# First-layer feed-forward batches 2 to 7 enter raw: turned on VectorE, centred weights, inverse variance on the output

### What is the reference?

```python
def _layernorm(x, axis=-1, eps=1e-05):
    m = jnp.mean(x, axis=axis, keepdims=True)
    v = jnp.var(x, axis=axis, keepdims=True)
    return (x - m) / jnp.sqrt(v + eps)

# _L0_ffn_ref: W_fc is 512 x 128, W_proj 128 x 512
h = jnp.square(jax.nn.relu(jnp.einsum('bsd,fd->bsf', x, W_fc)))
y = jnp.einsum('bsf,df->bsd', h, W_proj)
# then 5 steps of a spiking neuron driven by y; the result is the mean number of spikes

# _L0_attn_ref
h = _layer_norm(hidden_states, gamma, beta)
keys = jnp.einsum('bsd,ed->bse', h, Wk) + bk
values = jnp.einsum('bsd,ed->bse', h, Wv) + bv
key_att = jnp.einsum('bsd,ed->bse', keys, Wka) + bka
keys_weight = jnp.exp(key_att / jnp.sqrt(d_model))
keys_weight = keys_weight / jnp.cumsum(keys_weight, axis=1)
return jnp.cumsum(keys_weight * keys, axis=1) * values

# reference
x = x + 0.5 * _L0_ffn_ref(_layernorm(x, axis=-1), W_fc, W_proj)
x = x + _L0_attn_ref(_layernorm(x, axis=-1), ...)
x = x + 0.5 * _L0_ffn_ref(_layernorm(x, axis=-1), W_fc, W_proj)
```

### Which lines change?

For jobs 2 to 7 (first layer, batches 2 to 7) the input isn't normalised before the expansion. Relu followed by a square is homogeneous of degree 2 for positive factors, so the inverse deviation may be put on the output as the inverse variance, and the mean is taken off by weights multiplied with I - 1/128 once. The input is loaded a second time in blocks of 32 x 32 (runs of 32 elements), and a transposition of these blocks on VectorE gives the turned matrix. GpSimd makes the low part and adds the signs of these jobs; VectorE scales `work` in place before the signs, and ScalarE takes the first relu of the next job ahead of the first signs.

```diff
+FIRST_RAW = 2
+BLOCK = 32
+        self.raw = self.layer == "first" and self.batch >= FIRST_RAW
+        if self.raw:
+            self.sign_adds, self.pool_sign_adds = 0, 4
...
         @block.sync
+            def load_blocks(b):
+                for g in range(P // BLOCK):
+                    of = slice(g * BLOCK, (g + 1) * BLOCK)
+                    sp.dma_start(x_blocks[b][of, :, :], x_quads[b][:, :, of]).then_inc(blocks_loaded[b], 16)
...
+            load_blocks(2)
             for b in range(3, NB):
                 sp.dma_start(x_of["first"][b][:], x_tiles[b]).then_inc(x_loaded[b], 16)
+                load_blocks(b)
...
         @block.gpsimd
+            def raw_lo(j):
+                pool.wait_ge(x_turned_made[j.lane], j.raw_turn + 1)
+                pool.wait_ge(hi_made[j.lane], j.turn + 1)
+                nc.gpsimd.tensor_tensor(in_lo[j.lane][:], x_turned[j.lane][:], in_hi[j.lane][:].bitcast(F32),
+                                        ALU.subtract).then_inc(raw_lo_made[j.lane], 1)
...
             for i in range(FIRST_STEP, STEPS):
                 for j in feed_forward(i + 2):
-                    ff_normalise(j)
+                    if not j.raw:
+                        ff_normalise(j)
+                for j in feed_forward(i):
+                    ff_pool_sum(j, 1)
                 for b in attention(i + 2):
                     att_normalise(b)
+                for j in feed_forward(i):
+                    ff_pool_sum(j, 2)
+                    ff_pool_sum(j, 3)
+                    ff_pool_sum(j, 4)
                 for b in attention(i + 1):
                     att_guess_sum(b)
+                for j in feed_forward(i + 2):
+                    if j.raw:
+                        raw_lo(j)
+                for b in attention(i + 1):
                     att_guess_share(b)
                 for j in feed_forward(i):
                     ff_squares(j)
...
         @block.scalar
             def ff_hi(j):
+                if j.raw:
+                    act.wait_ge(x_turned_made[j.lane], j.raw_turn + 1)
+                    act.wait_ge(hidden_made[j.lane], NC * j.turn)
+                    nc.scalar.activation(in_hi[j.lane][:], x_turned[j.lane][:], ACT.Copy).then_inc(hi_made[j.lane], 1)
+                    return
...
             def ff_sign(j, k):
-                if k == 0:
+                if k == 0 and j.raw:
+                    act.wait_ge(y_scaled[j.lane], j.raw_turn + 1)
+                elif k == 0:
                     act.wait_ge(y_made[j.lane], j.turn + 1)
...
+                for j in feed_forward(i):
+                    if i and FeedForward(i - 1).raw:
+                        ff_relu(j, 0)
                 for j in feed_forward(i - 1):
                     ff_sign(j, 0)
                     ff_sign(j, 1)
                 for j in feed_forward(i):
-                    ff_relu(j, 0)
+                    if not (i and FeedForward(i - 1).raw):
+                        ff_relu(j, 0)
...
         @block.vector
+            def raw_layer_args(j):
+                nc.vector.tensor_reduce(var_eps[j.lane][:], moments[j.lane][:, :, 1:3], AXIS.X,
+                                        ALU.add).then_inc(raw_args_made[j.lane], 1)
+                nc.vector.reciprocal(inv_var[j.lane][:], var_eps[j.lane][:]).then_inc(inv_var_made[j.lane], 1)
+            def raw_turn_blocks(j):
+                dve.wait_ge(blocks_loaded[j.batch], 16 * (P // BLOCK))
+                if j.raw_turn:
+                    dve.wait_ge(raw_lo_made[j.lane], j.raw_turn)
+                nc.vector.transpose(x_turned[j.lane][:], flat(x_blocks[j.batch])).then_inc(x_turned_made[j.lane], 1)
+            def raw_scale(j):
+                dve.wait_ge(y_made[j.lane], j.turn + 1)
+                dve.wait_ge(inv_var_made[j.lane], j.raw_turn + 1)
+                y = work[j.lane][:].rearrange("p (t d) -> p t d", t=NT)
+                nc.vector.tensor_tensor(y, y, inv_var[j.lane][:].unsqueeze(2).to_broadcast([P, NT, P]),
+                                        ALU.mult).then_inc(y_scaled[j.lane], 1)
...
                 for j in feed_forward(i):
-                    if j.index > 0:
+                    if j.index > 0 and not j.raw:
                         ff_lo(j)
                 for b in attention(i - 2):
                     att_product(b)
                 for b in attention(i):
                     att_part_lo(b)
+                for j in feed_forward(i - 1):
+                    if j.raw:
+                        raw_scale(j)
...
                 for b in attention(i):
                     att_sum(b)
+                for j in feed_forward(i + 1):
+                    if j.raw:
+                        raw_turn_blocks(j)
...
         @block.tensor
             def ff_turn(j):
+                if j.raw:
+                    return
...
+                if j.raw:
+                    product(bank_of_hidden(j, c)[:], centred_hi[:, c, :], centred_lo[:, c, :], in_hi[j.lane][:],
+                            in_lo[j.lane][:], (raw_lo_made[j.lane], j.raw_turn + 1) if c == 0 else None
+                            ).then_inc(hidden_made[j.lane], 1)
+                    return
+            def centre_weights():
+                nc.tensor.matmul(share_bank[:], centre[:], flat(fc_lo), start=True, stop=False)
+                nc.tensor.matmul(share_bank[:], centre[:], flat(fc_hi), start=False, stop=True).then_inc(centred_mm, 1)
```

More of the change, by code:

```diff
@@ L70, in __init__, with normed_turn, raw_turn @@
             self.sign_parts, self.sign_adds, self.pool_sign_adds = 3, 2, 0
+        if self.raw:
+            self.sign_adds, self.pool_sign_adds = 0, 4
     def before(self, amount):
         return sum(amount(FeedForward(k)) for k in range(self.lane, self.index, 2))
+    @property
+    def normed_turn(self):
+        return self.before(lambda other: not other.raw)
+    @property
+    def raw_turn(self):
+        return self.before(lambda other: other.raw)
 def feed_forward(i):
@@ L255, in macaron_kernel @@
         normed = {k: sb(f"normed_{k}", [P, NT, P]) for k in KINDS}
+        x_blocks = {b: sb(f"x_blocks{b}", [P, S // BLOCK, BLOCK]) for b in range(FIRST_RAW, NB)}
+        x_turned = [sb(f"x_turned{l}", [P, S]) for l in LANES]
+        inv_var = [sb(f"inv_var{l}", [P, NT]) for l in LANES]
+        centre = sb("centre", [P, P], F32R)
+        centred_hi = sb("centred_hi", [P, NC, P], F32R)
+        centred_lo = sb("centred_lo", [P, NC, P], F32R)
         in_hi = [sb(f"in_hi{l}", [P, S], F32R) for l in LANES]
@@ L281, in macaron_kernel @@
         first_half_loaded = [sem(f"first_half_loaded{h}") for h in range(2)]
+        blocks_loaded = {b: sem(f"blocks_loaded{b}") for b in range(FIRST_RAW, NB)}
+        centre_made, centred_mm = sem("centre_made"), sem("centred_mm")
+        centred_hi_made, centred_ready = sem("centred_hi_made"), sem("centred_ready")
         x_loaded = {b: sem(f"x_loaded{b}") for b in range(1, NB)}
@@ L340, in wait_dve_square, with wait_pool_sums @@
             engine.wait_ge(squares_dve[j.lane], j.before(lambda k: len(k.dve_squares)) + j.dve_squares.index(c) + 1)
+        def wait_pool_sums(engine, j, upto):
+            engine.wait_ge(pool_sum_made[j.lane], j.before(lambda other: other.pool_sign_adds) + upto)
+        x_quads = x.rearrange("b (q r) d -> b r q d", r=BLOCK)
         x_tiles = x.rearrange("b (t p) d -> b p t d", p=P)
@@ L430, in ff_pool_sum @@
                         so_far = sign_sum[j.lane][:]
-                        pool.wait_ge(pool_sum_made[j.lane], j.before(lambda other: other.pool_sign_adds) + k - 1)
+                        wait_pool_sums(pool, j, k - 1)
                     else:
@@ L483, in ff_hi, with centred_hi_part @@
                     return
-                act.wait_ge(turned[j.lane], j.turn + 1)
+                if j.raw:
[3 more added lines that the diff above has]
+                    return
+                act.wait_ge(turned[j.lane], j.normed_turn + 1)
                 nc.scalar.activation(in_hi[j.lane][:], work[j.lane][:], ACT.Copy).then_inc(hi_made[j.lane], 1)
+            def centred_hi_part():
+                act.wait_ge(centred_mm, 1)
+                nc.scalar.activation(flat(centred_hi), share_bank[:], ACT.Copy).then_inc(centred_hi_made, 1)
             def ff_relu(j, c):
@@ L509, in ff_sign @@
                     return
-                if k == 0:
+                if k == 0 and j.raw:
+                    act.wait_ge(y_scaled[j.lane], j.raw_turn + 1)
+                elif k == 0:
                     act.wait_ge(y_made[j.lane], j.turn + 1)
-                if k == 0 and j.turn:
+                if k == 0 and j.before(lambda other: other.sign_adds):
                     wait_sums(act, j, 0)
+                if k == 0 and j.before(lambda other: other.pool_sign_adds):
+                    wait_pool_sums(act, j, 0)
                 if k >= j.sign_parts:
@@ L586, in _ @@
                     ff_square(j, 3)
+                if i == 1:
+                    centred_hi_part()
```

(20 more changed lines are left out.)

33 lines of the change are left out of this document (24 added, 9 removed).

### What does the profiler show before the change?

How to read it: one execution, slowest core, us unless ns; L and a number is a source line. 1 busy time by engine, 2 the same in 40 slices (tenths; PEclk the granted TensorE clock), 3 DMA queues, 4 the chain that set the end, 5 groups by cost and what they waited for, 6 DMA issues and landing times.

```text
span 148.3 us, 3010 instructions
## 1 busy us (share of the span) xinstructions
PE 141.9 (96%) x945; PEld 126.1 (85%) x945; DVE 126.2 (85%) x437; ACT 128.5 (87%) x255; POOL 96.5 (65%) x142
## 2 busy tenths in 40 slices
PE   7799999999999999999999999999899999999990
PEld 7599898889889899997988989888789898979790
DVE  3885478689699999999989999999999999464674
ACT  3376989899999998979999999799798997978861
POOL 1448135878799927993999899979953954450200
PEclk9999999999999999999999999999999999999999
DMA  4975000000000000000000000020020011120222
GB/s 136 266 207 151 4 2 0 0 0 7 0 0 0 4 4 0 0 0 0 4 0 2 0 0 4 2 70 1 0 73 4 25 46 38 37 71 0 71 71 71
DMA packets 10510, 5.09 MB, mean 34 GB/s; under 512 B 1152, under 2 KB 10496, under 8 KB 10496
## 3 DMA queue, kind: packets, MB, share of 16 engines
q1 hardware_dynamic: 9808, 4.53, 10.6%
q10 hardware_dynamic: 688, 0.39, 0.9%
HBM read 2.82 MB, written 2.10 MB: 33 GB/s over the span
## 4 chain that ended last, share of the span: by engine, by line
PE 38%; DVE 35%; ACT 13%; issue 7%; DMA 3%; POOL 2%; ACTq 1%; DVEq 0%
PE work L1000 16%; PE hidden L921 5%; PE hidden L925 4%; PE hidden L922 4%; DVE weight_sum L763 4%; ACT signs L517 4%; DVE stats_att L599 3%; ACT square L494 3%; DVE stats L599 3%; DMA proj_raw<-in_L_ffn_W_proj_dram 3%; DVE sign_sum L749 2%; ACT relu L489 2%; DVE attended L795 2%; DVE weight_key L770 2%; DVE share_bank L782 2%
## 5 line engine op out<-in xcount | busy, mean ns | idle before, releaser
L1000 PE MATMUL work<-proj_t,square 128*128 128x128 f32 x480 | 61.7, 276 | 0.1
L1000 PEld LDWEIGHTS work<-proj_t,square 128*128 128x128 f32 x480 | 59.1, 192 | 2.9 <-POOL square L422 0.5
L517 ACT ACTIVATE signs<-work 128x512 uint8<-128x512 f32 x73 | 41.3, 620 | 5.4 <-PE work L1000 5.4
L489 ACT ACTIVATE relu<-hidden 128x512 f32<-128x512 f32 x64 | 38.0, 627 | 0.0
L494 ACT ACTIVATE square<-relu 128x512 f32<-128x512 f32 x53 | 35.5, 670 | 0.3
L921 PE MATMUL hidden<-in_hi,fc_lo 128*128 128x512 f32 (+1 forms) x66 | 27.5, 417 | 0.1
L925 PE MATMUL hidden<-in_lo,fc_hi 128*128 128x512 f32 (+1 forms) x66 | 25.6, 389 | 0.0
L922 PE MATMUL hidden<-in_hi,fc_hi 128*128 128x512 f32 (+1 forms) x66 | 25.4, 385 | 0.0
L401 POOL TENSOR_TENSOR rstd<-var_eps,minus_half 128x4 f32<-128x4 f32 x15 | 15.4, 1024 | 14.8 <-DVE neg_mean L612 14.8
L407 POOL TENSOR_SCALAR normed_att<-x_att,neg_mean_att,rstd_att 128x128 f32<-128x128 f32 x32 | 18.2, 581 | 0.8
L672 DVE TENSOR_TENSOR in_lo<-work,in_hi 128x512 fp32r<-128x512 f32 x15 | 10.2, 678 | 9.1 <-ACT in_hi L485 9.0
(11 more groups left out here) (117 smaller groups left out, 250.9 us busy)
## 6 DMA issues: line engine op xcount, KB each, us to landing
x_first<-_attn_hidden_states_dram SPq DMA_DIRECT2D x7, 256.0 KB, 4.2
out_dram<-x_out SPq DMA_DIRECT2D x7, 256.0 KB, 2.2
out_dram<-x_out SPq DMA_DIRECT2D x4, 64.0 KB, 1.5
x_first<-_attn_hidden_states_dram ACTq DMA_DIRECT2D x1, 128.0 KB, 2.6
x_first<-_attn_hidden_states_dram SPq DMA_DIRECT2D x1, 128.0 KB, 2.4
fc_raw<-in_L_ffn_W_fc_dram SPq DMA_DIRECT2D x1, 128.0 KB, 2.8
fc_raw<-in_L_ffn_W_fc_dram ACTq DMA_DIRECT2D x1, 128.0 KB, 3.7
proj_raw<-in_L_ffn_W_proj_dram SPq DMA_DIRECT2D x1, 128.0 KB, 3.4
```

The costliest lines, as they stand in the source:

```text
L489: nc.scalar.activation(relu[j.lane][:, c, :], bank_of_hidden(j, c)[:], ACT.Relu).then_inc(relu_made[j.lane], 1)
L517: nc.scalar.activation(signs[j.lane][:, k, :], work[j.lane][:], func, bias=bias, scale=scale).then_inc(signs_made[j.lane], 1)
L1000: last = nc.tensor.matmul(work[j.lane][:, tokens], square[j.lane][:, c, tokens], proj_t[:, c, :], start=(c == 0 and t == 0), stop=(c == NC ...
```

### How fast was the old version?

| | before |
|---|---|
| time, median of 3 runs | 150.46 us (150.38 to 150.5) |
| profiled execution, its own time | 150.4 us |
| its span | 148.3 us |
| granted TensorE clock | 1.0 of full speed |
| TensorE matmul busy | 141.9 us (96%) |
| ScalarE busy | 128.5 us (87%) |
| VectorE busy | 126.2 us (85%) |
| GpSimd busy | 96.5 us (65%) |

### Did it help?

Change in run time: +8.0%.

The changed kernel takes 162.32 us (median of 8 runs, 162.19 to 162.6) against 150.35 us for the kernel before (median of 8). The ratio is 1.0801, with a 95% interval of 1.0788 to 1.0813: 12 us slower, where 3.5 us were forecast. The forecast range of 149 to 158 us does not hold it.

A forecast was written before the change was run, and what follows sets the result against it. The prediction held that all engines are full in mid-run and the order in which they meet decides. It summed 150.5 + 5.5 (ScalarE's losses) - 2 (coming back) = 154 us, range 149 to 158.

The forecast's parts named there:

- What bounds the kernel: Middle of the run, 35 to 65 us: nothing is idle, so moved work buys little; the order in which engines meet decides.
- That losing the transposes doesn't bring the expansion forward: TensorE loses four transposes per raw job, 0.44 us, 2.6 over six, but the last square still releases the last contraction.
- That the low part comes late behind three sums and guess_sum: On GpSimd the low part takes about 1.27 us, is ready at about 40.4 to 41, and delays the first relu equally.
- I expect ScalarE to lose 0.8 to 1.2 us in each of four attention steps: ScalarE loses that in four attention steps and 0.5 to 1 us in two others, some 5.5 us in all.
- VectorE gets "about the same size" as it loses: VectorE loses a low part (0.69) and four sign sums, and gets a block transposition and a scaling of similar size.
- About 2 us to come back: Gain of about 2 us from TensorE, from GpSimd freed ahead of the attention batches, and from job 2 starting earlier.

### Why the direction was right and the size wrong

**The main cause.** The change put work into three program orders that are all part of the loop from one step to the next: the low part and the sign sums into GpSimd's (some 3 us a step), the transposition and the scaling into VectorE's (1.4 us a step), and the relu ahead of the signs into ScalarE's. It also makes the statistics of a raw job one step later on VectorE. The kernel went from 150.35 to 162.32 us. Putting low part and sums back on VectorE (with the low part of the centred weights ahead of job 2's) gave 161.35 us, leaving out transposition and scaling gave 161.29, and doing both 156.04: either one alone gives little. With the statistics one step earlier and the relu behind the signs as well, 153.04 us. (Without the transposition and the scaling the data are wrong; those runs show only the time.)

The start differs by some 2 us from one execution to another, so the shares are read from the profiled executions between job 2 and job 15, each taken at the start of its in_hi (ScalarE's rounded copy, with which a job's expansion begins):

| kernel | us from job 2 to job 15 |
|---|---|
| before | 115.23 |
| changed | 126.53 |
| changed, transposition and scaling left out | 125.40 |
| changed, low part and sums back on VectorE, centred weights in time | 124.17 |
| changed, both of these | 120.21 |
| and the statistics one step earlier | 118.99 |
| and the relu behind the signs | 117.21 |

Of 11.3 us of loss in this stretch 6.3 are the two pairs together (1.1 and 2.4 singly), 1.2 the later statistics and 1.8 the relu's place once the pairs are gone. What makes up the last 2.0 us was not tested; VectorE's long low parts, told below, are the candidate. Some 0.8 us more are lost ahead of job 2, where ScalarE rounds the centred weights (0.58 us) right before in_hi; no run took that out, nor the second load of the input.

**What bounds the kernel: right.** The prediction said that all engines are full in the middle and that the order in which they meet decides. Total busy times moved by 2 us or less on ScalarE, VectorE and GpSimd, and the kernel lost 12.

**That losing the transposes doesn't bring the expansion forward: right as far as the runs show.** The last contraction waits for the last square; TensorE had 0.44 us less to do in each raw job and was busy for 12.49 of 15 us between 50 and 65, where it had been busy for 15.00. No kernel without the transposes came below the time before, 153.04 us being the best.

**That the low part comes late behind three sums and guess_sum: right, but at the far end.** It takes 1.28 us on GpSimd against 0.69 on VectorE. The prediction had it ready 2.3 to 2.9 us after the start of in_hi; it was ready after 2.9 us at job 4 and after 3.4 at job 5. At the hand-over to job 5 the third matmul waits 0.87 us for it, the relu 1.09 us.

**"I expect ScalarE to lose 0.8 to 1.2 us in each of four attention steps", and 0.5 to 1 in two others: the step that failed.** From in_hi of job 4 to that of job 8 the steps are longer by 1.8, 2.2, 1.2 and 2.9 us, and 2.0 us more came between jobs 9 and 10. The prediction priced one thing, the delay that the late low part causes on TensorE and ScalarE, and put at nothing what the changed orders do to one another. Two of these effects can be seen in the trace. First, GpSimd's queue closes a ring: the low part also delays guess_share, VectorE waits up to 1.5 us for that before it makes x_att, the statistics of x_att release rstd_att, and the sums and the low part stand behind it again. Between jobs 4 and 5 one round takes 11.53 us from one low part to the next, with no gap above 0.11 us between its instructions, where a step had taken 9.2 us. Second, this ring isn't the whole account: in the next round GpSimd waits 4.4 us for ScalarE, and that step is longer by 2.2 us all the same. With only the sums put back on VectorE the steps from job 4 to 5 and from 5 to 6 became only 0.6 us shorter each (159.88 us in all), and with only the low part put back nothing was gained (164.01 us, 2.0 of them by a pause of TensorE between jobs 2 and 3). It took both pairs, the low part and the sums as well as the transposition and the scaling, to give back 6.3 us. What set each single step was not taken apart.

**VectorE gets "about the same size" as it loses: right as a sum, wrong as a price.** 0.69 us for the transposition, 0.69 for the scaling and 0.18 for the reciprocal replace a low part of 0.69 and four sums of 0.28, and its busy total went from 126.2 to 126.7 us. The prediction put this exchange at nothing, and with low part and sums back on VectorE, leaving out the transposition and the scaling gave 5.3 us (161.35 to 156.04; 4.0 from job 2 to job 15). Of the pieces that came the scaling stands between the contraction and the signs, and the transposition ahead of weight_key, which frees the bank for the attention's turning. In step 7 VectorE also makes statistics for two jobs, which cost 1.2 us between jobs 7 and 8 once the two pairs were out.

**"About 2 us to come back": failed.** No gain shows: job 2 was to start earlier and its in_hi starts 0.8 us later (21.83 against 21.04), and GpSimd, freed of the normalisation (3.2 us a job: 1.02 for rstd and four times 0.53), was given 3.1 us of other work that stands later in its round.

**Not seen at all: the end of the raw jobs.** The sums of job 7 run on GpSimd together with the normalisations of the second layer; the step from job 9 to job 10 took 11.29 us instead of 9.28. With the sums alone back on VectorE it took 9.24 us, and the kernel 159.88.

**Why the obvious repair fails.** With low part and sums back on VectorE the kernel took 163.16 us, no better. Part of that is a stall in step 2: the low part of the centred weights stood behind that of job 2, TensorE paused for 2.26 us and went on at the lower clock; with the two in the other order it took 161.35. For the rest, VectorE was busy for 14.93 of 15 us between 65 and 80, and the low part wasn't the old one: with both operands in SBUF it took up to 1.66 us beside a GpSimd instruction, against at most 0.69 from PSUM. The page "SBUF — State Buffer" of the Trainium skill, section "SBUF: two separate sides", has the rule: VectorE and GpSimd share a pair of SBUF ports, whoever comes first holds it for the whole instruction, and a VectorE instruction with two SBUF inputs needs it against a GpSimd instruction that reads SBUF. The trace agrees: each long low part ends 0.54 or 0.55 us behind the guess_sum or guess_share that ran when it started, and a guess_share that started during a low part took 1.74 to 1.76 us instead of 1.28. How much of the loss this makes was not tested by itself.

### What carries over to other kernels?

When all engines are nearly full, draw the ring before summing the work: start at an instruction that is to be moved, follow who waits for it, and go on until the chain comes back to it in the next step; a step can't be shorter than such a ring, but it need not be the only chain of about that length: here taking a part out of it gave 0.6 us a step at most between jobs 4 and 6. Equal work on an engine isn't equal cost: ask of each piece that goes whether anybody waited for it, and of each that comes what stands behind it in that engine's order. An experiment that takes back one part of such a change can show 1 us while two together give 6, so plan the corners in pairs before calling a part harmless. When the start of the kernel differs between executions, compare a stretch of the trace that leaves it out: by the times alone the earlier statistics gave nothing and the relu 3.1 us, by the trace 1.2 and 1.8. And look at the steps where the changed jobs end, as there the old and the new work of an engine fall together.

### What did the runs show of the hardware?

- A VectorE subtraction of 128 x 512 with one operand in PSUM takes 0.66 to 0.69 us whatever GpSimd does; with both operands in SBUF 0.66 to 1.77 us. The long ones started during a GpSimd operation on two 128 x 512 operands (1.28 us) and ended 0.54 or 0.55 us behind it; such a GpSimd operation that started during a low part took 1.74 to 1.76 us. Beside GpSimd's normalisation the low part took 0.66 to 0.69 us.
- A block transposition of 128 x 512 fp32 (32 x 32 blocks) on VectorE takes 0.69 us. The four loads that it needs for each batch, in runs of 32 elements, land after 2.6 us (median), and the full-row load of a batch after 3.5. The 12,674 packets more (23,184 against 10,510) are not among the longer waits of any engine after the start, though the DMA engines were busy all the time from 12 to 16 us (27% of it before).
- GpSimd takes 1.28 us for the low part that VectorE makes in 0.69, and 0.46 us for a sum of 128 x 128 int32 that VectorE makes in 0.28 as 128 x 256 uint16.
- A pause of 2.26 us on TensorE was followed by matmuls 0.43 us apart instead of 0.23, with a granted clock of 0.5 of full speed (1.2 GHz) in that slice. With the low part alone back on VectorE the same pause was followed first by four distances of 0.23 to 0.31 us and then by ones of 0.43, and the slices show 0.6 and 0.8.
